# A graph layer's split products: one wait at each of TensorE's three products, and a ring of one-slab tiles

## The diff under test

A tile of the ring holds one slab: `PER_TILE` is 1, so the ring has eight tiles, loaded by DMAs of 512 KB. TensorE waits ahead of each product for what that product reads, `rest_ready` is raised after `a_rest` alone, and a new semaphore, `g_rest_ready`, after `g_rest`. In a shared block the loop over the two accumulators is now inside the loop over the products. The tiles that GpSimd loads early into `h_all` are of one slab too.

```diff
-PER_TILE = 2
+PER_TILE = 1
...
-                if j == 1 or j % PER_TILE == 0:
-                    v = (CHUNKS - 1 - j) // PER_TILE
+                for v in (CHUNKS - 1 - j,) if j > 1 else (CHUNKS - 2, CHUNKS - 1):
                     pool.dma_start(early_tiles[v], adj_t[chunks[EARLY][1] * TILES_OF_ROWS + v]
                                    ).then_inc(early_loaded[v], 16)
...
-                    rest = nc.vector.tensor_tensor(a_rest[:, u % DEPTH], slab_of(blk, u),
-                                                   a_high[:, u % DEPTH].bitcast(F32), ALU.subtract)
+                    nc.vector.tensor_tensor(a_rest[:, u % DEPTH], slab_of(blk, u),
+                                            a_high[:, u % DEPTH].bitcast(F32), ALU.subtract).then_inc(rest_ready, 1)
                     if u % HALF == 0 and splits_rows(blk):
                         dve.wait_ge(g_high_ready, rows_split(blk) * 2 + (u // HALF + 1))
-                        rest = nc.vector.tensor_tensor(
+                        nc.vector.tensor_tensor(
...
-                            ALU.subtract)
-                    rest.then_inc(rest_ready, 1)
+                            ALU.subtract).then_inc(g_rest_ready, 1)
...
+            PRODUCTS = (g_high, a_high), (g_high, a_rest), (g_rest, a_high)
+
+            def wait_for(blk, u, w, a):
+
+                new_rows = u % HALF == 0 and splits_rows(blk)
+                if (w, a) == (g_high, a_high):
+                    pe.wait_ge(high_ready, blk.n * SLABS + (u + 1))
+                    if new_rows:
+                        pe.wait_ge(g_high_ready, rows_split(blk) * 2 + (u // HALF + 1))
+                elif a is a_rest:
+                    pe.wait_ge(rest_ready, blk.n * SLABS + (u + 1))
+                elif new_rows:
+                    pe.wait_ge(g_rest_ready, rows_split(blk) * 2 + (u // HALF + 1))
+
...
-                    pe.wait_ge(rest_ready, blk.n * SLABS + (u + 1))
-                    for g, acc, opens in accs:
-                        for w, a in ((g_high, a_high), (g_high, a_rest), (g_rest, a_high)):
+                    for w, a in PRODUCTS:
+                        wait_for(blk, u, w, a)
+                        for g, acc, opens in accs:
                             for half in range(HALVES):
```

More of the change, by code:

```diff
@@ L249, in build @@
         g_high_ready = sem("g_high_ready")
+        g_rest_ready = sem("g_rest_ready")
         rest_ready = sem("rest_ready")
@@ L252, in build @@
         first_half_summed = sem("first_half_summed")
-        first_slab_loaded = sem("first_slab_loaded")
         half_loaded = [sem(f"half_loaded{q}") for q in range(2)]
@@ L360, in load_block @@
                         sp.wait_ge(rest_ready, blk.n * SLABS + (PER_TILE * (v + 1) - SLABS * last))
-                    if blk.chunk == 0 and blk.slab == 0 and v == 0:
+                    if blk.chunk == 0 and blk.slab == 0 and v < 2:
                         continue
@@ L367, in _ @@
                 sp.dma_start(x_raw[:, cols(q)], x_rows[0, :, cols(q)]).then_inc(half_loaded[q], 16)
-            sp.dma_start(a_ring[:, 0, 0], adj_t[0, :, 0]).then_inc(first_slab_loaded, 16)
+            sp.dma_start(a_ring[:, 0], adj_t[0]).then_inc(tile_loaded[0], 16)
             sp.wait_ge(half_loaded[0], 16)
-            sp.dma_start(a_ring[:, 0, 1], adj_t[0, :, 1]).then_inc(tile_loaded[0], 16)
-            sp.wait_ge(first_slab_loaded, 16)
+            sp.dma_start(a_ring[:, 1], adj_t[1]).then_inc(tile_loaded[1], 16)
+            sp.wait_ge(tile_loaded[0], 16)
             for c in range(len(chunks)):
@@ L388, in _ @@
                                     base=0, pattern=[[-1, P]], channel_multiplier=1).then_inc(identity_set, 1)
-            pool.wait_ge(first_slab_loaded, 16)
+            pool.wait_ge(tile_loaded[0], 16)
             pool.dma_start(x_raw[:, chunk_cols(1)], x_rows[1]).then_inc(rows_loaded[1], 16)
@@ L462, in split_block @@
                     if u % PER_TILE == 0:
-                        if blk.chunk == 0 and blk.slab == 0 and u == 0:
-                            act.wait_ge(first_slab_loaded, 16)
-                        elif blk.chunk == EARLY:
+                        if blk.chunk == EARLY:
                             act.wait_ge(early_loaded[u // PER_TILE], 16)
@@ L468, in split_block @@
                             act.wait_ge(tile_loaded[u // PER_TILE], blk.n * 16 + (16 if blk.chunk < EARLY else 0))
-                    if blk.chunk == 0 and blk.slab == 0 and u == 1:
-                        act.wait_ge(tile_loaded[0], 16)
                     if blk.chunk > 0 or blk.slab > 0 or u >= DEPTH:
@@ L885, in last_slabs @@
                     for u in range(SLABS - BY_HALVES, SLABS):
-                        if half == 0:
-                            pe.wait_ge(rest_ready, blk.n * SLABS + (u + 1))
-                        for w, a in ((g_high, a_high), (g_high, a_rest), (g_rest, a_high)):
+                        for w, a in PRODUCTS:
+                            if half == 0:
+                                wait_for(blk, u, w, a)
                             mm = nc.tensor.matmul(acc[:, cols(half)], w[:, g, u], a[:, u % DEPTH, cols(half)],
```

## The program it belongs to

```python
h = jnp.maximum(_layernorm(x), 0.0)
x = x + (h @ W_self.T + (adj @ h) @ W_neigh.T + b)      # layer 0
h = jnp.maximum(_layernorm(x), 0.0)
h = jax.nn.relu(jnp.matmul(adj, jnp.matmul(h, W1)) + b1) # layer 1, first step
h = jax.nn.relu(jnp.matmul(adj, jnp.matmul(h, W2)) + b2) # layer 1, second step
return x + h
```

## Where the time went without the edit

| | |
|---|---|
| time, median of 3 executions | 2180.39 us (2179.93 to 2180.75) |
| the profiled execution: its time, its span | 2180.3 us, 2178.5 us |
| granted TensorE clock | 1.000 |
| TensorE matmuls (PE) | busy 2164.9 us, 99% of the span, 9820 instructions |
| TensorE weight loads (PEld) | busy 1798.1 us, 83% |
| VectorE (DVE) | busy 1662.8 us, 76% |
| ScalarE (ACT) | busy 1418.8 us, 65% |
| chain that ended last | PE 95%, DVE 2%, ACT 1%, DMA 1%, issue 1% |
| DMA | 600.32 MB, 276 GB/s over the span; 85122 packets, 9456 of them under 512 B |
| DMAs of the matrix | 551 of 1024 KB and 2 of 512 KB by SyncE, 4 of 1024 KB by GpSimd |

### Profiler output for the unedited kernel

One profiled execution on the slowest core, in us unless ns is written; L12 is line 12 of the kernel. 1 busy time (PEld: TensorE's weight loads), 2 busy tenths in 40 slices (PEclk: granted clock), 3 DMA queues, 4 the chain that ended last, 5 costly groups with the idle time before them and its releaser, 6 DMA issues.

```text
span 2178.5 us, 27282 instructions
## 1 busy us (share of the span) xinstructions
PE 2164.9 (99%) x9820; PEld 1798.1 (83%) x9820; DVE 1662.8 (76%) x1744; ACT 1418.8 (65%) x1552; POOL 18.4 (1%) x40
## 2 busy tenths in 40 slices
PE   8999999999999999999999999999999999999999
PEld 7888888888888888888888888888888888888887
DVE  8998878786776765866878686777786777777799
ACT  8898776675665654655766565666675666656575
POOL 0000000000000000000000000000000000000000
PEclk9999999999999999999999999999999999999999
DMA  9998888686766665766877676767676767778795
GB/s 363 367 360 331 310 309 291 249 305 253 263 253 222 242 231 193 262 239 215 311 275 293 236 293 233 271 266 270 255 294 253 271 249 291 267 271 308 291 362 204
DMA packets 85122, 600.32 MB, mean 276 GB/s; under 512 B 9456, under 2 KB 9712, under 8 KB 14000
## 3 DMA queue, kind: packets, MB, share of 16 engines
q1 hardware_dynamic: 80352, 579.90, 71.8%
q0 software_dynamic: 4688, 19.34, 2.4%
HBM read 590.81 MB, written 8.39 MB: 275 GB/s over the span
## 4 chain that ended last, share of the span: by engine, by line
PE 95%; DVE 2%; ACT 1%; DMA 1%; issue 1%; SPq 0%; DVEq 0%; ACTq 0%
PE lead_acc L873 52%; PE side_acc L873 27%; PE work_ps L873 14%; PE work_ps L815 2%; DVE a_rest L634 1%; DMA a_ring<-in_adj_t 1%; ACT a_high L473 1%; PE side_acc L815 1%; DVE g_rest L638 0%; PE work_ps L808 0%; ACT h_all L430 0%; DVE stats L577 0%; PE lead_acc L889 0%; DVE mean_var L586 0%; DVE x_buf L627 0%
## 5 line engine op out<-in xcount | busy, mean ns | idle before, releaser
L634 DVE TENSOR_TENSOR a_rest<-a_ring,a_high 128x1024 fp32r<-128x1024 f32 x1104 | 1326.0, 1221 | 493.4 <-ACT a_high L473 481.7
L473 ACT ACTIVATE a_high<-a_ring 128x1024 fp32r<-128x1024 f32 x1104 | 1161.4, 1058 | 718.0 <-PE side_acc L873 596.8
L873 PE MATMUL lead_acc<-a_high,g_high 128*128 128x512 f32 x1738 | 540.3, 392 | 3.0 <-DVE g_rest L638 2.5
L873 PE MATMUL lead_acc<-a_rest,g_high 128*128 128x512 f32 x1738 | 535.8, 389 | 0.0
L873 PE MATMUL lead_acc<-a_high,g_rest 128*128 128x512 f32 x1738 | 535.2, 389 | 0.0
L873 PEld LDWEIGHTS lead_acc<-a_rest,g_high 128*128 128x128 f32 x1738 | 326.3, 188 | 68.3
L873 PEld LDWEIGHTS lead_acc<-a_high,g_rest 128*128 128x128 f32 x1738 | 326.3, 188 | 68.0
L873 PEld LDWEIGHTS lead_acc<-a_high,g_high 128*128 128x128 f32 x1738 | 322.4, 188 | 71.6 <-DVE a_rest L634 3.3
L873 PE MATMUL side_acc<-a_high,g_high 128*128 128x512 f32 x896 | 276.4, 390 | 1.4 <-DVE g_rest L638 1.4
L873 PE MATMUL side_acc<-a_high,g_rest 128*128 128x512 f32 x896 | 276.0, 389 | 0.0
L873 PE MATMUL side_acc<-a_rest,g_high 128*128 128x512 f32 x896 | 275.9, 389 | 0.0
(11 more groups left out here) (57 smaller groups left out, 466.0 us busy)
## 6 DMA issues: line engine op xcount, KB each, us to landing
a_ring<-in_adj_t SPq DMA_DIRECT2D x551, 1024.0 KB, 4.9
x_rows<-x_buf POOLq DMA_DIRECT2D x8, 512.0 KB, 5.3
h_all<-in_adj_t POOLq DMA_DIRECT2D x4, 1024.0 KB, 5.9
part<-in_x_rows POOLq DMA_DIRECT2D x7, 512.0 KB, 6.1
out_rows<-o_buf POOLq DMA_DIRECT2D x7, 512.0 KB, 4.0
h_all<-x_rows POOLq DMA_DIRECT2D x6, 512.0 KB, 3.5
a_ring<-in_adj_t SPq DMA_DIRECT2D x2, 512.0 KB, 5.4
part<-in_x_rows SPq DMA_DIRECT2D x2, 256.0 KB, 2.8
```

The lines of the kernel that those rows point to most:

```text
L473: nc.scalar.activation(a_high[:, u % DEPTH], slab_of(blk, u), ACT.Copy).then_inc(high_ready, 1)
L634: rest = nc.vector.tensor_tensor(a_rest[:, u % DEPTH], slab_of(blk, u), a_high[:, u % DEPTH].bitcast(F32), ALU.subtract)
L873: mm = nc.tensor.matmul(acc[:, cols(half)], w[:, g, u], a[:, u % DEPTH, cols(half)], start=opens and u == 0 and (w, a) == (g_high, a_high) ...
```

## A guess before measuring

TensorE was taken to bound the kernel, its matmuls busy for 2164.9 of 2178.5 us. Gains of 0.5 + 0.7 + 2.5 = 3.7 us, up to about 6, led to a forecast of 2176.5 us, range 2172.5 to 2181.5.

## Timing with the edit

About level: a run takes 0.26% less time than it did.

The changed kernel takes 2175.26 us (median of 12 executions, 2174.72 to 2176.20), the kernel before 2180.72 us beside it (12 executions): the ratio is 0.9974, with an interval of 0.9966 to 0.9981. It is faster by 5.46 us, a quarter of a per cent.

A forecast was written before the change was run, and what follows sets the result against it.

The forecast's parts named there:

- The likelier case by the prediction: Whole kernel: a time within 0.2% of the kernel before, chance 0.48, against 0.44 for faster and 0.08 for slower.
- The smaller DMAs should cost nothing: Matrix loads: packets of 4.1 KB at 0.18 us and 7.2 KB at 0.31 us, the same price per byte.
- the start: First slabs: about 0.75 us could come forward, but the pause at 26.92 for `a_rest` leaves some 0.5 us lasting.
- the other pauses: Remaining pauses for `g_rest`, about 2.4 us, go for the most part; 2.5 us in the sum.
- The price per byte: DMA queues q0 and q1: packets of 4.1 KB and 7.2 KB on average cost the same per byte.
- the pause near 213 us: TensorE's pause at 213.37 us goes wholly, 0.7 us in the sum.
- what modelled ends hide: At each stall of TensorE, modelled ends of matmuls hide a little more pause, an estimated 0.1 to 0.2 us.
- waits already met cost nothing: TensorE's matmul stream: met waits vanish, as one per slab does now, with 3.0 us idle before 1738 matmuls.
- the strongest way to a slower kernel: First 200 us: twice as many DMAs make TensorE wait for the matrix, about 2186 us; chance of slower 0.08.

## Afterwards

### Why the prediction was right, and where it was not

**The main cause.** TensorE no longer stands at a slab's first product for remainders that only the second and third product read. With the three waits put on the kernel before, and nothing of the ring, it took 2176.39 us against 2180.48, and its last weight product (the last piece of TensorE's work) began 4.49 us earlier. Of this, 4.18 us are due to the waits and 0.31 us to a load that landed earlier in that execution. The whole change brings the last weight product forward by 5.23 us, and the median by 5.46 us (2180.72 to 2175.26 us).

**The time.** The prediction said 2176.5 us, with 2172.5 to 2181.5 us, and a chance of 0.44 for a gain of more than 0.2% against 0.48 for less. It was 2175.26 us, a gain of 0.26% (0.19 to 0.34%). The likelier case by the prediction was a gain within 0.2%; the measured one was larger, by the term named next.

**The step that failed: "The smaller DMAs should cost nothing", and its silence on what they give.** The sum, 0.5 us at the start, 0.7 near 213 us and 2.5 for the other pauses, had no term for the ring. With the ring alone the kernel was 1.30 us ahead of before 44 us into the run and 0.85 us ahead at its last weight product; in the whole change the ring gives 1.05 of the 5.23 us. The cause, as the traces show it, is the load of the seventh and eighth slab. In the kernel before ScalarE stood 0.95 us, until 19.32 us, for the 1 MB load that holds both, and from the seventh slab's remainder on VectorE had work without a pause and couldn't make up for it. With one-slab tiles the seventh slab is there in time, its remainder begins at 18.70 us and not at 20.42, and about a microsecond of that lasts. The wait stood in the trace of the kernel before. The Trainium skill, page "DMA: Bandwidth & Descriptors", section "Why a DMA increments its semaphore by 16 and not by 1", says that only the full count of a DMA's semaphore means that all its data has landed. The traces agree: the copies of a pair that shares a load start back to back after one wait (0.95 us at 19.32 us), and with a load for each slab the eighth has a wait of its own (1.52 us at 19.47 us).

**The price per byte was not the same either.** The prediction took 8 KB and 4 KB packets to cost alike per byte from two queues of the kernel before. The same bytes on queue q1 (579.9 MB) took 71.8% of the engines' span before and 77.1% after; with the waits alone it was 71.7%, with the ring alone 76.7%. So twice as many packets take 7% more DMA time. By the single packets of the traces it is the 4 KB packets that do it: 70528 packets of 8 KB took 0.352 us each on average before, 141312 of 4 KB took 0.188 us each after. The packets of 4 bytes, 8928 before and 17744 after, took 0.009 us each and make up 0.2 of the 5.3 points. It cost nothing here: from 44 to 203 us the changed kernel kept its lead of 1.7 us. The Trainium skill, same page, section "Specifications", gives 512 B as the least transfer for full rate; by that figure alone 4 KB and 8 KB would not differ. They do in these traces, and the measurement decides.

**Right: the start, as far as the waits go.** Forecast 0.5 us, because at the pause of 26.92 us, which is for `a_rest`, only one pair of matmuls can go ahead. With the waits alone the kernel was 0.76 us ahead by 30 us, 0.31 us of it from the earlier load of the seventh slab; 0.45 us are left, the step of one pair.

**Right: the pause near 213 us.** Forecast 0.7 us, measured 0.76 us (0.76 with the waits alone, 0.02 with the ring alone). The reason given, that it is for `g_rest`, was half of it: with only the wait for `g_rest` moved and `a_rest` still waited for first, just 0.31 us came.

**Right in size, not in detail: the other pauses.** Forecast 2.5 us for them with what modelled ends hide; measured 0.2 us near 38 us and 2.7 us between 1021 and 1850 us, 2.9 us together. That the two sums lie so near is in part luck, as two errors go against each other. The prediction held that a late `g_rest` is covered by 0.9 us of other products. But `a_rest` runs ahead of `g_rest` on VectorE and is late with it, and behind each pause the next pair of matmuls comes about 0.1 us late. Near 38 us a pause of 0.77 us gave back 0.2 us only. On the other side there were pauses that the idle time ahead of matmuls doesn't show: six ahead of weight loads for `work_ps`, 1.6 us in all before and absent after. This is the kernel before, waits of the weight loads (us in total, times, longest):

```profile
PEld work_ps L873 <- DVE g_rest L638: 1.6, 6, 0.3
```

At each of the six, from 1095 to 1825 us, the changed kernel gains 0.13 to 0.14 us, which is what such a pause costs the matmuls.

**Right: waits already met cost nothing.** The prediction held that a wait that is met vanishes in the stream of matmuls. TensorE has three waits a slab and more, yet between 218 and 1021 us, over 800 us of loops, the changed kernel moved by 0.04 us against the kernel before, and matmuls keep the step of 0.45 us a pair.

**Right: the strongest way to a slower kernel didn't come.** It was that twice as many DMAs make TensorE wait for the matrix in the first 200 us. In the changed kernel ScalarE waits for a load of the matrix only in the first 26 us, and TensorE was ahead of before at every mark.

**Where both waits are needed.** With `a_rest` still waited for ahead of the first product the kernel took 2177.51 us, and 1.65 of the 5.23 us by which the last weight product came sooner were lost. The new order of the loops gave nothing: with the old one the kernel took 2175.02 us, with it 2175.26 us.

### What to carry to other kernels

- A semaphore that means "all operands of this step are ready" makes the first matmul wait for the last operand. In a kernel whose TensorE is busy for 99% of the span, the idle time listed ahead of the first product (4.4 us here) is a first guess at what finer waits give back (4.2 us), but not pause by pause: one near 213 us gave back more than its listed 0.57 us (0.76), one near 39 us less than its 0.59 (0.2), and six showed only ahead of weight loads. Waits that are met cost nothing.
- A pause that names one releaser may stand for two in a row on the same engine. Look at what that engine did just before; moving only the wait for the last one leaves the pause for the one ahead of it.
- A smaller tile of a ring is worth something only where a consumer waits for a load and the engine behind it has no slack to make up for it, here at the seventh slab. The eleventh slab's copy waited longer (1.24 us) and mattered to nobody. To bring the first load 0.4 us forward didn't help, as a later one was what the chain stood for.

### What was not expected of the hardware

- Halving the DMAs from 1 MB to 512 KB, and their packets from 8 KB to 4 KB, raised the time of the same bytes by 7% (71.8% to 77.1% of the engines' span). The middle value of an 8 KB packet is 0.309 us and of a 4 KB packet 0.159 us, 3% more per byte; the rest is in packets that took longer.
- ScalarE's copy of the first slab began at 6.27 to 6.50 us in four kernels with the one-slab ring, at 7.19 and 7.35 us in two with two-slab tiles, and at 6.98 and 7.11 us in the two in which only its layout in HBM was exchanged. By these two, of one execution each, part of it follows the layout; the rest is open.
- After TensorE has waited for an operand, the next pair of matmuls follows after 0.53 to 0.58 us instead of 0.45, so each such stop costs about 0.1 us on top of its wait (1032.21 to 1032.79 us in the kernel before, 1029.77 to 1030.34 us in the kernel after).
- The kernel with the ring alone lost 0.4 us of its lead between 1059 and 1850 us, and the kernel before with contiguous first slabs lost about as much between 1021 and 1120 us. Both have the old waits; what moves these small pauses from kernel to kernel stays open.
